# Three small moves in a local-attention and feed-forward kernel: a gate matmul placed behind the transposes of the probabilities, input loads on a semaphore of their own, and GpSimd's first weight halves split over two blocks

## The chip, the cores and the metric

The kernel runs on one core of a Trainium2 chip. The metric is the device time in microseconds of one execution, the median over the runs.

## The reference, cut to what matters

The input is x, 4 batches of 512 tokens with 128 channels. The same stack of six layers, with the same weights, is applied twice, with a global attention between the two:

```python
x = x + 0.5 * ffn_stack(layernorm(x), ...)
x = x + global_attention(layernorm(x), ...)     # 16 heads of 8, sigmoid scores
x = x + 0.5 * ffn_stack(layernorm(x), ...)

# ffn_stack, six layers (16 heads of 64, windows of 32 tokens that look one window back)
for i in range(6):
    x = attn_layer(shift_tokens(x), Wqkv[i], q_scale[i], k_scale[i], Wo[i]) + x
    x = ffn_layer(shift_tokens(x), ln_g[i], ln_b[i], W1[i], b1[i], W2[i], b2[i]) + x

# ffn_layer
xn = (x - mu) / jnp.sqrt(var + 1e-05) * g + bln
hg = xn @ W1 + b1
a, gate = jnp.split(hg, 2, -1)                  # 341 columns each
return a * jax.nn.gelu(gate) @ W2 + b2
```

## The kernel before, in words

The program is a row of blocks: a first block that loads the inputs and turns them so that channels lie on partitions, a norm, the first stack, a norm, the global attention, a norm, the second stack, a norm, and the store. A block ends when all five engines have ended their part of it. Inside a block each engine runs its own list of instructions in the order written, and waits on semaphores for the others.

**The stack.** The work is cut into tiles of 128 tokens, four tiles to a batch, four batches to a layer. The engines' programs call `step` once a tile, with s = 0 to 3 for the place of the tile in its batch. A step holds three tiles at different ages. For tile T (`now`), PE multiplies the input by the query and key weights in four chunks of 512 columns (`project`, L624 to L626: three passes, since the weights and inputs are each split in a high and a low half of 16 bits); ACT squares each chunk for the norm (`squares`, L853), DVE applies the rotary tables (L1023, L1024). For tile T-1 (`one`), PE transposes the normalised queries and keys (`turn_qk`, L648), ACT copies them (`store_qk`, L898), PE makes the scores (L658, L665), and DVE subtracts the row's maximum. For tile T-2 (`two`), ACT takes the exponential (L873), DVE and POOL (GpSimd) divide by the sum (L1070, L1177), PE transposes the probabilities (`turn_prob`, L678), ACT copies them (`store_prob`, L879), PE multiplies them by the values (`outputs`, L692), and ACT copies that out (`store_out`, L886).

The feed-forward part of a batch is spread over the steps of the next two batches. For batch B-2, step s = 1 holds the three gate chunks: `f_gate` (L733, two passes of 512 columns in 32-bit floats; PE), `f_gelu` (L931; ACT), and `f_up` (L738; PE) with `f_gated` (L1093; DVE). `f_gate(B, f)` for f = 1 and 2 waits until ACT has read chunk f-1, since all three use the same PSUM bank. Before the first of the three, ACT loads the table set for gelu (L945), and after the last the one for exponentials (L974). There are 48 such steps, 24 batches in each of the two stacks. In 44 of them all three tiles are there (22 in each stack); the other four lie at the ends of the stacks.

The order of PE in that step is written out in `step`, L756 to L826. Around the change it is: `project` chunk 2, `f_gate(B - 2, 1)`, `turn_prob(T - 2)` in two halves of four transposes, `project` chunk 3, `turn_qk` chunk 2, `outputs(T - 2)`, `f_gate(B - 2, 2)`. Each half of `turn_prob` writes a PSUM bank that also takes the transposes of the queries, so its first transpose waits for ACT's copy of those (`act_k`), and for the division of its probabilities (`dve_pn`, `pool_pn`). ACT's own order in this step (L933 to L982) is: `squares` 0, exponential, table load, gelu 0, `squares` 1, in ten of the 44 steps a piece of the next layer's weights (`high_w`, L909), `store_qk` 0 and 1, `store_prob`, `squares` 2, gelu 1, `squares` 3, `store_qk` 2, `store_out`, `store_qk` 3, gelu 2, table load, and the logarithm and exponential for the norm (L863, L868), on which DVE's L1041 waits.

**The start.** In the first block SP issues 31 loads in a row. The first ten (identity, x, four attention weights, masks, rotary tables, slot signs, selectors) add to one semaphore, `loaded`; DVE (L355) and PE (L362) wait for all ten. SP then goes on with the weights of the first layer. In the norm that follows, ACT also scales and rounds the first layer's weights (`first_high`) and POOL makes six low halves (`first_low`, L321) and four pieces of the scaled table (`scale_table`, L308). The stack's first block then begins with POOL's clearing of two rows (L1262), SP's shifted copy of the input, and POOL's `low_in` (L1192).

Of the kernel before, what the change touches and what calls it, by code (L numbers as in the profile page):

```python
# [21 lines left out]
TILES = SEQ // P  # L22
# [57 lines left out]
def build(nc, x_in, gWq, gWk, gWv, gWo, Wqkv, q_scale, k_scale, Wo, ln_g, ln_b, W1, b1, W2, b2,  # L80
          rope_in, ident_in, mask_in, slot_in, sel_in, out):
    ctx = ExitStack()
    with ctx:
# [4 lines left out]
        ident = sb("ident", [P, P])  # L88
# [72 lines left out]
        def sem(name):  # L161
            return ctx.enter_context(nc.semaphore(name))

        loaded = sem("loaded")
        const_ready = sem("const_ready")

# [96 lines left out]
        x_flat = x_in.rearrange("b (t p) d -> p (b t) d", p=P)  # L263
        n_x = BATCHES * TILES
        xtok = arena[:, 0:n_x * DIM].rearrange("p (t d) -> p t d", d=DIM)
        gw_in = hid[:, 0, :].rearrange("p (k c) -> p k c", k=4)
# [39 lines left out]
        def scale_table(pool, L, s):  # L306
            pool.wait_ge(t_loaded, (L + 1) * (16 * T_DMAS))
            pool.tensor_tensor(table[:, s, :, :], rope[:, s, :, :], qks[:, :, :], ALU.mult).then_inc(pool_tab, 1)  # L308
# [5 lines left out]
                act.wait_ge(act_wst, layer_done(0, 3, 4))  # L314
                act.activation(w_hi[:, c * CH:(c + 1) * CH], w_stage[:, c * CH:(c + 1) * CH], ACT.Copy).then_inc(act_whi, 1)

        def first_low(pool):
            scale_table(pool, 0, 0)
            for c in range(6):
                pool.wait_ge(act_whi, layer_done(0, c, 6))  # L320
                pool.tensor_tensor(w_lo[:, c * CH:(c + 1) * CH], w_stage[:, c * CH:(c + 1) * CH],  # L321
                                   w_hi[:, c * CH:(c + 1) * CH], ALU.subtract).then_inc(pool_wlo, 1)
            for s in range(1, TILES):
                scale_table(pool, 0, s)

        with nc.Block() as block:
            @block.sync
            def _(sp):
                for s, credit in credits.values():
                    if credit:  # L330
                        sp.sem_inc(s, credit)
                sp.dma_start(ident[:, :], ident_in).then_inc(loaded, 16)
                sp.dma_start(xtok, x_flat).then_inc(loaded, 16)
                for i, w in enumerate((gWq, gWk, gWv, gWo)):
                    sp.dma_start(gw_in[:, i, :], w).then_inc(loaded, 16)
                sp.dma_start(maskf[:, :, :], mask_in).then_inc(loaded, 16)
                sp.dma_start(rope[:, :, :, :], rope_in.rearrange("(t p) k d -> p t k d", p=P)).then_inc(loaded, 16)
                sp.dma_start(slot[:, :], slot_in).then_inc(loaded, 16)
                sp.dma_start(sel[:, :, :, :], sel_in).then_inc(loaded, 16)
                stage_weights(sp, 0)  # L340
                load_scales(sp, 0)
                load_out_weights(sp, 0)
                load_ffn_weights(sp, 0)

            @block.gpsimd
            def _(pool):
                pool.memset(mean_w[:, :], 1.0 / DIM)
                pool.memset(ones_w[:, :], 1.0)
                pool.memset(half_neg[:, :], -0.5)
                pool.memset(xsh[:, 0:1], 0.0)  # L350
                pool.memset(f_in[:, 0:1], 0.0).then_inc(const_ready, 1)

            @block.vector
            def _(dve):
                dve.wait_ge(loaded, 160)  # L355
                dve.tensor_scalar(centre_w[:, :], ident[:, :], 1.0 / DIM, None, ALU.subtract)
                dve.tensor_copy(identb[:, :], ident[:, :])
                dve.tensor_copy(maskb[:, :, :], maskf[:, :, :]).then_inc(const_ready, 1)

            @block.tensor  # L360
            def _(pe):
                pe.wait_ge(loaded, 160)  # L362
                for g in range(4):
                    if g >= 2:
                        pe.wait_ge(init_act, g - 1)
                    for i in range(4):
                        last = pe.transpose(tr[g % 2][:, i * P:(i + 1) * P], xtok[:, 4 * g + i, :], ident[:, :])
                    last.then_inc(init_pe, 1)
                pe.wait_ge(init_act, 3)
                for i in range(4):  # L370
                    last = pe.transpose(tr[0][:, i * P:(i + 1) * P], gw_in[:, i, :], ident[:, :])
                last.then_inc(init_pe, 1)

            @block.scalar
            def _(act):
                for g in range(4):
                    act.wait_ge(init_pe, g + 1)
                    act.activation(resid[:, g, :], tr[g % 2][:, :], ACT.Copy).then_inc(init_act, 1)
                act.wait_ge(init_pe, 5)
                act.activation(gwT[:, :, :], tr[0][:, :].rearrange("p (k c) -> p k c", k=4), ACT.Copy)  # L380
                act.activation(veps[:, 0:1], ident[:, 0:1], ACT.Copy).then_inc(init_act, 1)
# [101 lines left out]
        def stack(half):  # L483
# [135 lines left out]
            def pe_program(pe):  # L619
# [8 lines left out]
                def project(T, q, s, c):  # L628

                    pe.wait_ge(*((act_v, tile_done(T - 1, c, 2)) if c < 2 else (dve_rot, tile_done(T, c - 2, 4))))  # L630
                    three_pass(proj[c % 2][:, :], q, slice(s * P, (s + 1) * P),
                               lambda w: w[:, c * CH:(c + 1) * CH]).then_inc(pe_qk, 1)
# [38 lines left out]
                def turn_prob(T, p, followed):  # L671

                    for par in range(2):
                        if followed:
                            pe.wait_ge(act_k, tile_done(T + 1, par, 4))
                        pe.wait_ge(*((dve_pn, tile_done(T)), (pool_pn, tile_done(T)))[par])
                        for i in range(4):
                            last = pe.transpose(tr[par][:, i * P:(i + 1) * P],  # L678
                                                prob[:, p, par, 2 * i:2 * i + 2, :].rearrange("q n k -> q (n k)"), ident[:, :])
                        last.then_inc(pe_tp, 1)  # L680
# [75 lines left out]
                def step(span, L, new_layer, B, L_prev, q, s):  # L756

                    T = B * TILES + s
# [32 lines left out]
                    if now:  # L791
                        if new_layer:
                            weights_ready(L, first, 2)
                        project(T, q, s, 2)
                    if s == 1 and f2:
                        f_gate(B - 2, 1)
                    if two:
                        turn_prob(T - 2, s % 2, one)
                    if now:
                        if new_layer:  # L800
                            weights_ready(L, first, 3)
# [357 lines left out]
            def pool_program(pool):  # L1159
# [30 lines left out]
                def low_in(B, q):  # L1190
                    pool.wait_ge(act_in, batch_done(B))
                    pool.tensor_tensor(in_lo[:, q, :], xsh[:, :], in_hi[:, q, :], ALU.subtract).then_inc(pool_lo, 1)  # L1192
# [69 lines left out]
                pool.memset(vtok[P - WIN:P, TILES - 1, :, :], 0.0).then_inc(v_zeroed, 1)  # L1262
                pool.wait_ge(v_zeroed, half + 1)
                low_in(B_FIRST, 0)
                layer(L0, True, False)
                with pool.Fori(1, DEPTH - 1) as l:
                    layer(l + L0, False, False)
# [339 lines left out]
```

## Time and profile before

| | |
|---|---|
| median of 3 runs | 3753.81 us (3735.99 to 3755.34) |
| the profiled execution | 3746.85 us |
| its span, first to last instruction | 3744.7 us |
| mean granted TensorE clock | 0.960 |
| busy: PE, DVE, ACT, POOL | 3356.3, 2842.1, 2247.6, 2339.7 us |
| first stack begins | about 52 us |

The span is the time from the first to the last instruction; the time of the run lies 2.15 us above it. The busy time of PE is that of matmuls whose ends are modelled, so 90% busy doesn't mean that PE has no room. A wait that the profile puts down to "issue" is one in which the engine waited for nothing that the profile shows.

### The profile page before, as it was taken

The page shows a single profiled execution, that of the slowest core. Times are in us where ns is not written, and L with a number is a line of the kernel's source. Part 1 is how long each engine was busy: PE and PEld are TensorE (multiplying, and loading weights), DVE is VectorE, ACT ScalarE, POOL GpSimd, SP SyncE. Part 2 cuts the span into 40 slices and gives each one's busy share as a digit, 9 for nine tenths or more (in the row PEclk, how much of TensorE's full clock was granted, in tenths as well). Part 3 has the DMA queues.
Part 4 walks back from the last instruction along what each step waited for, and adds up shares of the span by engine and source line. Part 5 has one row for each costly group of instructions (what it writes and reads, how often), then busy time and mean ns, then how long its engine had stood idle before and what let it go on. Part 6 is the DMA issues. An engine that isn't in the chain of part 4 may idle for free. (4 is left out here: it accounts for less than half of the span.)

```text
span 3744.7 us, 153226 instructions
## 1 busy us (share of the span) xinstructions
PE 3356.3 (90%) x61692; PEld 2153.0 (57%) x61692; DVE 2842.1 (76%) x4178; ACT 2247.6 (60%) x4098; POOL 2339.7 (62%) x2167
## 2 busy tenths in 40 slices
PE   5899998998998999996999789999999999999997
PEld 2566665665666666663222466666666666666664
DVE  4888887887887888883332777888888888888883
ACT  3566665665665665662565455666666666666663
POOL 4777676776776677672000666767777777767772
PEclk8999999999999999998999999999999999999998
DMA  3334234334334333220100223333333333323321
GB/s 113 85 79 125 74 90 111 80 86 109 84 82 112 81 83 99 72 76 16 30 1 1 57 75 80 90 83 87 84 81 87 87 78 90 86 70 101 74 75 38
DMA packets 216960, 290.99 MB, mean 78 GB/s; under 512 B 61068, under 2 KB 105864, under 8 KB 215304
## 3 DMA queue, kind: packets, MB, share of 16 engines
q1 hardware_dynamic: 216200, 280.54, 29.1%
q8 instruction: 515, 8.44, 1.0%
q14 instruction: 245, 2.01, 0.2%
HBM read 43.43 MB, written 10.49 MB: 14 GB/s over the span
## 5 line engine op out<-in xcount | busy, mean ns | idle before, releaser
L1165 POOL TENSOR_TENSOR rot<-t 128x512 f32<-128x512 f32 x768 | 974.7, 1273 | 323.5 <-DVE t L1024 315.8
L1171 POOL TENSOR_TENSOR qkn<-rot,rn 128x512 f32<-128x512 f32 x768 | 792.1, 1042 | 164.4 <-DVE rn L1047 161.3
L1023 DVE TENSOR_TENSOR t<-ps,table 128x512 f32<-128x512 f32 x768 | 525.9, 685 | 209.5 <-ACT sq L853 204.8
L1177 POOL TENSOR_TENSOR prob<-prob,rsum 128x512 f32<-128x512 f32 x192 | 296.8, 1546 | 436.1 <-DVE rsum L1066 436.1
L624 PE MATMUL ps<-w_pair,in_hi 128*128 128x512 f16 x1152 | 453.0, 393 | 77.2 <-issue 41.8
L1024 DVE TENSOR_TENSOR t<-ps,table 128x512 f32<-128x512 f32 x768 | 521.7, 679 | 0.0
L853 ACT ACTIVATE sq<-ps 128x512 f32<-128x512 f32 x768 | 443.7, 601 | 120.1 <-PE ps L626 112.6
L692 PE MATMUL sv_all<-pT,arena 64*64 64x32 f32 x24576 | 411.7, 220 | 67.4 <-issue 66.8
L1030 DVE TENSOR_REDUCE n<-sq 128x16 f32<-128x1024 f32 x384 | 463.9, 1208 | 0.0
L625 PE MATMUL ps<-w_pair,in_hi 128*128 128x512 f16 x1152 | 451.3, 392 | 6.1 <-issue 6.1
L859 ACT ACTIVATE arena<-ps 128x512 f32<-128x512 f32 x384 | 227.7, 593 | 380.2 <-PE ps L626 379.0
L648 PE MATMUL ps<-ident,qkn 128*128 128x128 f32 x3072 | 450.8, 277 | 0.7 <-POOL qkn L1171 0.5
L626 PE MATMUL ps<-w_pair,in_lo 128*128 128x512 f16 x1152 | 450.8, 391 | 0.0
L692 PEld LDWEIGHTS sv_all<-pT,arena 64*64 64x64 f32 x24576 | 385.7, 135 | 107.3 <-issue 107.2
L648 PEld LDWEIGHTS ps<-ident,qkn 128*128 128x128 f32 x3072 | 366.3, 142 | 115.5 <-issue 37.2
L706 PE MATMUL ps<-oT,wo_sb 128*128 128x256 f32 x1536 | 379.8, 391 | 4.1 <-issue 4.0
L665 PE MATMUL sv_all<-kT,qT 64*32 64x64 f32 x24576 | 307.6, 229 | 73.6 <-issue 73.3
L886 ACT ACTIVATE oT<-sv_all 128x512 f32<-128x512 f32 x384 | 208.4, 595 | 260.4 <-PE sv_all L692 260.4
L665 PEld LDWEIGHTS sv_all<-kT,qT 64*32 64x32 f32 x24576 | 265.2, 107 | 160.5 <-issue 160.4
L879 ACT ACTIVATE pT<-ps 128x512 f32<-128x512 f32 x384 | 211.5, 596 | 224.9 <-PE ps L678 224.4
L706 PEld LDWEIGHTS ps<-oT,wo_sb 128*128 128x128 f32 x1536 | 293.8, 197 | 57.0 <-issue 11.7
L1054 DVE TENSOR_REDUCE smax<-sv_all 128x16 f32<-128x1024 f32 x192 | 234.2, 1220 | 109.5 <-PE sv_all L665 107.3
(125 smaller groups left out, 5102.0 us busy)
## 6 DMA issues: line engine op xcount, KB each, us to landing
arena<-arena SPq DMA_DIRECT2D x1152, 128.0 KB, 2.4
arena<-arena SPq DMA_DIRECT2D x768, 64.0 KB, 2.0
w_pair<-w_split SPq DMA_DIRECT2D x44, 256.0 KB, 5.1
w_stage<-in_L_ffn_Wqkv SPq DMA_DIRECT2D x6, 1536.0 KB, 8.4
w_split<-split SPq DMA_DIRECT2D x30, 256.0 KB, 2.8
wo_sb<-in_L_ffn_Wo SPq DMA_DIRECT2D x12, 512.0 KB, 4.1
xsh<-xs SPq DMA_DIRECT2D x48, 128.0 KB, 2.6
f_in<-xs SPq DMA_DIRECT2D x48, 128.0 KB, 2.2
```

Source lines behind the costliest of these rows:

```text
L624: pe.matmul(dst, in_hi[:, q, cols], wcols(w_hi), start=True, stop=False)
L625: pe.matmul(dst, in_hi[:, q, cols], wcols(w_lo), start=False, stop=False)
L626: return pe.matmul(dst, in_lo[:, q, cols], wcols(w_hi), start=False, stop=True)
L648: last = pe.transpose(tr[c % 2][:, i * P:(i + 1) * P], qkn[:, 0, c, i * P:(i + 1) * P], ident[:, :])
L665: last = pe.matmul(sv[par][w * WIN:(w + 1) * WIN, pair * KEYS:(pair + 1) * KEYS], qT[r, p, pair, w * WIN:(w + 1) * WIN], kT[r, p, pair, w ...
L692: last = pe.matmul(sv[half_of][par * DH:(par + 1) * DH, j * P + w * WIN:j * P + (w + 1) * WIN], vw[r, v, w, j * P + par * DH:j * P + (par ...
L706: last = pe.matmul(fa[:, 0:2 * P], wo_sb[:, c, :], oT[:, c, cols], start=c == 0, stop=c == PAIRS - 1)
L1023: dve.tensor_tensor(t1[:, b, :].rearrange("p (h d) -> p h d", d=DH), src, cos, ALU.mult)
L1024: dve.tensor_tensor(t2[:, b, :].rearrange("p (h k d) -> p h k d", k=2, d=hd), halves, sin, ALU.mult).then_inc(dve_rot, 1)
L1030: dve.tensor_reduce(n2[:, 2 * h:2 * h + 2, :], sq[:, 2 * h:2 * h + 2, :].rearrange("p c (h d) -> p (c h) d", d=DH), axis=AX.X, op=ALU.add) ...
L1165: pool.tensor_tensor(rot[:, c, :], t1[:, c % 2, :], t2[:, c % 2, :], ALU.add).then_inc(pool_add, 1)
L1171: pool.tensor_tensor(qkn[:, 0, c, :].rearrange("p (h d) -> p h d", d=DH), rot[:, c, :].rearrange("p (h d) -> p h d", d=DH), rn[:, c, :].un ...
```

## The change

It does three things. On PE, `f_gate(B - 2, 1)` moves from before `turn_prob` to behind it. In the first block, the loads of the identity, of x and of the four attention weights add to a new semaphore `x_loaded`, for which alone PE waits; DVE waits for both semaphores. In the first norm, POOL makes four low halves and then one piece of the table; the other two low halves and three pieces come in the stack's first block, behind `low_in`.

```diff
+        x_loaded = sem("x_loaded")
         loaded = sem("loaded")
...
-        def first_low(pool):
-            scale_table(pool, 0, 0)
-            for c in range(6):
+        def first_low(pool, cs=range(4), tiles=(0,)):
+            for c in cs:
                 pool.wait_ge(act_whi, layer_done(0, c, 6))
                 pool.tensor_tensor(w_lo[:, c * CH:(c + 1) * CH], w_stage[:, c * CH:(c + 1) * CH],
                                    w_hi[:, c * CH:(c + 1) * CH], ALU.subtract).then_inc(pool_wlo, 1)
-            for s in range(1, TILES):
+            for s in tiles:
                 scale_table(pool, 0, s)
...
-                sp.dma_start(ident[:, :], ident_in).then_inc(loaded, 16)
-                sp.dma_start(xtok, x_flat).then_inc(loaded, 16)
+                sp.dma_start(ident[:, :], ident_in).then_inc(x_loaded, 16)
+                sp.dma_start(xtok, x_flat).then_inc(x_loaded, 16)
                 for i, w in enumerate((gWq, gWk, gWv, gWo)):
-                    sp.dma_start(gw_in[:, i, :], w).then_inc(loaded, 16)
+                    sp.dma_start(gw_in[:, i, :], w).then_inc(x_loaded, 16)
...
-                dve.wait_ge(loaded, 160)
+                dve.wait_ge(x_loaded, 96)
+                dve.wait_ge(loaded, 64)
...
-                pe.wait_ge(loaded, 160)
+                pe.wait_ge(x_loaded, 96)
...
+                    if two:
+                        turn_prob(T - 2, s % 2, one)
                     if s == 1 and f2:
                         f_gate(B - 2, 1)
-                    if two:
-                        turn_prob(T - 2, s % 2, one)
...
                 low_in(B_FIRST, 0)
+                if half == 0:
+                    first_low(pool, (4, 5), range(1, TILES))
                 layer(L0, True, False)
```

All lines below the first edit lie one to three lines further down in the changed file (L733 is L734 there, L678 is L679). The order of PE around the gate matmul in a step with s = 1, before:

```order
L624 MATMUL ps<-w_pair,in_hi 128x512 [waits dve_rot]
L625 MATMUL ps<-w_pair,in_hi 128x512
L626 MATMUL ps<-w_pair,in_lo 128x512
L733 MATMUL ps<-sqd,w_sb 128x512 [waits act_gelu]
L678 MATMUL ps<-ident,prob 128x128 [waits dve_pn,act_k]
L678 MATMUL ps<-ident,prob 128x128 x3
L678 MATMUL ps<-ident,prob 128x128 [waits pool_pn,act_k]
L678 MATMUL ps<-ident,prob 128x128 x3
L624 MATMUL ps<-w_pair,in_hi 128x512 [waits dve_rot]
L625 MATMUL ps<-w_pair,in_hi 128x512
```

and with the change:

```order
L625 MATMUL ps<-w_pair,in_hi 128x512 [waits dve_rot]
L626 MATMUL ps<-w_pair,in_hi 128x512
L627 MATMUL ps<-w_pair,in_lo 128x512
L679 MATMUL ps<-ident,prob 128x128 [waits dve_pn,act_k]
L679 MATMUL ps<-ident,prob 128x128 x3
L679 MATMUL ps<-ident,prob 128x128 [waits pool_pn,act_k]
L679 MATMUL ps<-ident,prob 128x128 x3
L734 MATMUL ps<-sqd,w_sb 128x512 [waits act_gelu]
L625 MATMUL ps<-w_pair,in_hi 128x512 [waits dve_rot]
L626 MATMUL ps<-w_pair,in_hi 128x512
```

The gate matmul (L733, then L734) has gone from before the eight transposes to behind them; the wait for ACT's first gelu goes with it, and no other row moves. The order of POOL over the end of the first norm and the beginning of the first stack, before:

```order
L441 TENSOR_TENSOR rall<-vall,half_neg 128x16 [waits ln_dve]
L308 TENSOR_TENSOR table<-rope,qks 128x256 [waits t_loaded]
L321 TENSOR_TENSOR w_pair<-w_stage,w_pair 128x512 [waits act_whi] x6
L308 TENSOR_TENSOR table<-rope,qks 128x256 [waits t_loaded] x3
L398 UNCONDITIONAL_BRANCH
L1280 UNCONDITIONAL_BRANCH [waits barrier_Pool_Activation_PE_DVE_SP_gather]
L1262 MEMSET arena 32x1024
L1192 TENSOR_TENSOR in_lo<-xsh,in_hi 128x512 [waits act_in,v_zeroed]
L1165 TENSOR_TENSOR rot<-t 128x512 [waits dve_rot,pool_qkn] x4
```

and with the change:

```order
L442 TENSOR_TENSOR rall<-vall,half_neg 128x16 [waits ln_dve]
L321 TENSOR_TENSOR w_pair<-w_stage,w_pair 128x512 [waits act_whi] x4
L309 TENSOR_TENSOR table<-rope,qks 128x256 [waits t_loaded]
L399 UNCONDITIONAL_BRANCH
L1283 UNCONDITIONAL_BRANCH [waits barrier_Pool_Activation_PE_DVE_SP_gather]
L1263 MEMSET arena 32x1024
L1193 TENSOR_TENSOR in_lo<-xsh,in_hi 128x512 [waits act_in,v_zeroed]
L321 TENSOR_TENSOR w_pair<-w_stage,w_pair 128x512 [waits act_whi] x2
L309 TENSOR_TENSOR table<-rope,qks 128x256 [waits t_loaded] x3
L1166 TENSOR_TENSOR rot<-t 128x512 [waits dve_rot,pool_qkn] x4
```

Two low halves (L321) and three pieces of the table have gone behind `low_in`'s subtraction, ahead of the first rotary addition (L1165, then L1166); the first piece of the table now comes behind the low halves.

## Rows read from the trace of the kernel before

**Rows 1.** Waits, whole span: engine line, released by, us in total, times, longest us.

```profile
PE ps L733 <- ACT gel L931: 29.7, 42, 3.8
...
DVE ya L1041 <- ACT y L868: 47.8, 50, 2.2
...
PE sv_all L692 <- issue: 66.8, 57, 2.1
```

**Rows 2.** Timeline, one step s = 1: start us, us, instruction, [idle before it].

```profile
883.87 1.02 PE L733 MATMUL ps<-sqd,w_sb 128*128 128x512 f32 x2
...
884.73 1.02 PE L738 MATMUL ps<-sqd,w_sb 128*128 128x512 f32 x2
...
887.73 0.69 ACT L931 ACTIVATE gel<-ps,b_sb 128x512 f32<-128x512 f32 x1
...
888.12 1.55 POOL L1177 TENSOR_TENSOR prob<-prob,rsum 128x512 f32<-128x512 f32 x1 [1.80 <-DVE rsum L1066]
...
888.31 0.59 ACT L853 ACTIVATE sq<-ps 128x512 f32<-128x512 f32 x1
...
888.47 1.12 PE L733 MATMUL ps<-sqd,w_sb 128*128 128x512 f32 x2 [0.55 <-ACT gel L931]
888.79 1.09 ACT L898 ACTIVATE qT<-ps 128x512 f32<-128x512 f32 x2
...
889.44 1.15 PE L678 MATMUL ps<-ident,prob 128*128 128x128 f32 x8
...
890.19 1.09 ACT L879 ACTIVATE pT<-ps 128x512 f32<-128x512 f32 x2 [0.32 <-PE ps L678]
890.42 0.38 PE L624 MATMUL ps<-w_pair,in_hi 128*128 128x512 f16 x1
...
891.60 2.07 PE L692 MATMUL sv_all<-pT,arena 64*64 64x32 f32 x128
891.64 0.70 ACT L931 ACTIVATE gel<-ps,b_sb 128x512 f32<-128x512 f32 x1
...
893.79 1.08 ACT L886 ACTIVATE oT<-sv_all 128x512 f32<-128x512 f32 x2 [0.47 <-PE sv_all L692]
...
898.30 0.19 DVE L1041 TENSOR_TENSOR ya<-y 128x32 f32<-128x32 f32 x1 [0.88 <-ACT y L868]
```

**Rows 3.** Timeline of PE: outputs of the first and last of the 20 with a stall.

```profile
407.16 0.31 PE L692 MATMUL sv_all<-pT,arena 64*64 64x32 f32 x6 [1.11 <-issue]
...
3565.91 0.55 PE L692 MATMUL sv_all<-pT,arena 64*64 64x32 f32 x23 [1.63 <-issue]
```

**Rows 4.** Timeline, first block and first norm: SP's last issue, PE, POOL, DVE.

```profile
25.63 0.43 SPq L293 DMA_DIRECT2D vec<-in_L_ffn_b  x1
...
26.50 6.36 PE L451 MATMUL ps<-resid,mean_w 128*128 128x512 f32 x8 [6.08 <-PEq L326]
...
40.97 8.51 POOL L321 TENSOR_TENSOR w_pair<-w_stage,w_pair 128x512 f16<-128x512 f32 x6
...
46.16 2.47 DVE L425 TENSOR_TENSOR xs<-xs,ps 128x512 f32<-128x512 f32 x4
...
49.44 2.08 POOL L308 TENSOR_TENSOR table<-rope,qks 128x256 f32<-128x256 f32 x3
```

**Rows 5.** Timeline, first tile of the stack: POOL and DVE.

```profile
60.55 2.50 POOL L1165 TENSOR_TENSOR rot<-t 128x512 f32<-128x512 f32 x2 [3.73 <-DVE t L1024]
...
62.62 0.68 DVE L1023 TENSOR_TENSOR t<-ps,table 128x512 f32<-128x512 f32 x1
```

**Rows 6.** Windows: us, busy (count) of PE, PEld, DVE, ACT, POOL, granted clock, DMA.

```profile
912.23:914.88 2.65, 2.65 (x135) 1.78 (x134) 2.58 (x6) 1.35 (x4) 1.28 (x1) 1.00 0.49 111
930.20:934.11 3.91, 3.91 (x135) 2.15 (x136) 3.01 (x7) 1.06 (x3) 2.97 (x3) 0.64 0.01 4
998.85:1000.66 1.81, 0.00 (x2) 0.00 (x1) 0.94 (x1) 0.00 (x0) 1.81 (x2) 1.00 0.16 23
1001.30:1004.70 3.40, 3.40 (x9) 1.94 (x8) 2.52 (x3) 1.43 (x3) 2.79 (x4) 0.50 0.11 21
```

## The prediction, made before the change was run

> **What bounds the kernel now.** I read the waits first, then the timeline of one step, then the start. Over the whole span PE stands idle 29.7 us before a gate matmul, 42 times, until ACT has finished a gelu [rows 1]. DVE waits 47.8 us in 50 pieces at L1041 for ACT's exponential [rows 1]; there are 48 steps with s = 1, so this wait is nearly one to each of them, and marks the step in which ACT, with two table loads and three gelus more, is late. The question is what makes ACT late there.
>
> The timeline of one such step tells it [rows 2]. ACT ends gelu 0 at 887.73 + 0.69 = 888.42. The gate matmul starts at 888.47, and PE had been idle 0.55 us before it. ACT meanwhile squares (888.31) and copies two turned queries from 888.79 on, 1.09 us for the two, so the first is out at about 889.35 and the second at 889.88. The transposes of the probabilities need those copies; they start at 889.44, and PE shows no idle time before them. So **the gate matmul sits in a gap** that is there anyway: from the end of gelu 0 until the first copy is out, about 0.95 us. After that ACT waits for PE: 0.32 us before the copies of the probabilities, 0.47 us before the copies of the outputs. Then come the last copy, gelu 2, the table load and the two small activations, without a longer pause, and DVE's L1041 at 898.30 has waited 0.88 us for them [rows 2]. The chain is ACT (gelu 0, squares, copies), PE (transposes, project 3, outputs), ACT (output copies to the exponential), DVE.
>
> **The change, part by part.**
>
> *The gate matmul.* It removes and adds nothing: two passes of 512 columns change place. What they take of PE is read where they stand packed, from 883.87 to the next matmul at 884.73: **0.86 us** [rows 2]. At the old place they cost nothing, since the transposes behind them start 0.09 us after the copy they need (889.44 against about 889.35). At the new place the transposes can't start earlier by more than that 0.09, for the copy comes no sooner; the second half waits for the copy at 889.88 and for POOL's division, which ends at 888.12 + 1.55 = 889.67. PE is therefore idle from 887.92 (888.47 less 0.55) until about 889.4, and pays 0.86 us behind the transposes, at 890.42, where project 3 stands now. Who waits for what comes later? Gelu 1 starts at 891.64 behind ACT's own work; the gate would now be done at about 890.42 + 1.12 = 891.54, just in time. The outputs start at 892.46 in place of 891.60, and ACT, which waits for them already at 893.79, waits 0.86 longer. All that follows on the chain moves with it, and nothing of the step before is relieved. Lower bound 0 us for a step, upper bound 0.86; I take the upper in a step in which PE runs through.
>
> *Stalls that may swallow it.* PE also has idle time that nothing in the profile explains: 66.8 us in 57 pieces inside or before the outputs' matmuls [rows 1]. Stepping through the timeline, I count 20 of the 44 full steps s = 1 with such a pause of over a microsecond inside the outputs, always in the same two batches of a layer; the first is 1.11 us, the last 1.63 us [rows 3]. They look like instructions arriving late. If what they wait for was asked for before PE reached the outputs, it arrives at the same time as before, and a PE that comes 0.86 us later finds 0.86 us less of pause. I take that for these 20 steps, because ACT's releases, which the sequencer follows, don't move; cost 0. In the other 24 steps there is no pause to swallow it: 24 x 0.86 = **20.6 us**. The bounds are 0 and 44 x 0.86 = 37.8.
>
> The Trainium skill (Runtime: NRT & Kernel Launch, Instruction fetch mechanics) says that the next block of instructions is fetched while the current one executes, and that crossing a block's end is mostly hidden. Taken at its word it leaves no pause to swallow anything, which is the second rival below; the pauses of 1.11 and 1.63 us [rows 3] speak against "hidden" here, though no row shown says when the fetch was asked for.
>
> *The clock.* PE's idle time before the transposes becomes one piece of about 0.55 + 0.95 = 1.5 us instead of 0.55. Near such pieces the granted clock can fall: PE did nothing from 998.85 to 1000.66, and from 1001.30 the granted clock was 0.50, the level of 1.2 GHz [rows 6]. What a fall costs is seen by the same 135 matmuls of one step's second half: 2.65 us at clock 1.00, 3.91 us at 0.64 [rows 6], so 1.26 us. Bounds for 44 steps: 0 and 55 us. The idle piece is shorter than the 1.81 us of the row, so I take a fall in about one step of ten, 4 or 5 x 1.26, **5 us**.
>
> *The separate semaphore.* PE can begin some microseconds earlier in the first block. It gains nothing: that block lasts until SP has issued its last load, at 25.63 + 0.43 = 26.06, and PE's first matmul of the next block follows at 26.50, after 6.08 us of idle time [rows 4]. DVE waits for both semaphores and is as before. Cost and gain 0; the cover is gone only if SP's issues shrink by over 6 us.
>
> *The low halves.* POOL ends the first norm at 49.44 + 2.08 = 51.52, DVE at 46.16 + 2.47 = 48.63 [rows 4]. A low half takes 8.51 / 6 = 1.42 us, a piece of the table 2.08 / 3 = 0.69. Without two halves and three pieces POOL ends about 4.9 us earlier, at 46.6, and DVE's end sets the block's: a gain of 2.9. The 4.9 us return in front of the first rotary addition, where POOL is idle 3.73 us now [rows 5]. The addition comes 1.2 us late, ends at 60.55 + 1.25 + 1.2 = 63.0 by the old count, and DVE's third rotary, which needs it and starts at 62.62, is 0.4 us late [rows 5]. Net **-2.5 us**, between -2.9 and -1.7 (the whole 1.2 lost).
>
> **Sum**, against the profiled execution's 3746.85 us: + 20.6 + 5 - 2.5 = 3770, which is 0.6% above it. The median of the three runs, 3753.81, lies 7 us above that execution and the lowest 11 us below, so I leave the sum where it is. A difference of 0.5%, 19 us, is about what a measurement of this kernel can tell from no change; the forecast lies just beyond.
>
> **The rivals.**
> 1. *Nothing is swallowed.* What the 20 pauses wait for is asked for by PE's own progress; then they move with it and all 44 steps pay: 3746.85 + 37.8 + 5 - 2.5 = **3787**. For it: the pauses stand at nearly the same matmul each time. Against: they differ by half a microsecond for the same code [rows 3].
> 2. *All is swallowed (the other side: not slower).* In the other 24 steps the delayed work also runs into later pauses of the same kind, whose ends don't move. Each would have to lose 0.86 us before DVE's next wait. Then only the start and the clock are left: 3746.85 - 2.5 + 5 = **3749**. It decides as soon as the share of steps that pay falls under about 20 of 44 (20 x 0.86 + 2.5 = 19.7). For it: 66.8 us of unexplained idle time before one line alone [rows 1]. Against: in the step shown there is none between the gate and L1041.
> 3. *The clock falls in most steps.* 44 x 1.26 = 55, with 20.6 and -2.5: **3820**. Against: the idle piece is shorter than the one in the row.
> 4. *Faster by more than 19 us.* The transposes could only start 0.09 us earlier, 4 us over 44 steps, and the start gives at most 2.9; only a luckier fall of the pauses and the clock gives the rest. About 3725.
>
> **Chances.** The forecast's case 0.45, rival 1 0.22, rival 2 0.22, rival 3 0.07, rival 4 0.04. The forecast's case lies on the bound, a little over it: of its 0.45 I count 0.29 slower, 0.16 within. Slower by over 0.5%: 0.29 + 0.22 + 0.07 = 0.58. Within: 0.16 + 0.22 = 0.38. Faster: 0.04. The range takes in rival 2 but for its lower tail, and rival 1 with 10 us for the clock and the base: 3745 to 3797. The forecast's own range is 3758 to 3782.
>
> **What would show it.** In the changed profile the gate matmul should follow the transposes without idle time, the transposes should wait about 1.5 us for ACT's copy, and ACT's wait before the output copies should be 1.3 us in place of 0.47 in steps like the one shown, and unchanged in the 20 with a pause. The 29.7 us of idle time before L733 should shrink to what gates 0 and 2 wait, and appear before the transposes. The stack should begin near 49 us. The forecast is wrong if ACT's copies start sooner, if the pauses keep their length, or if clock levels of 0.50 stand at every s = 1.

## The result, and the profile after

| | before | changed |
|---|---|---|
| median of 17 runs each, us | 3749.26 | 3766.43 |
| lowest to highest, us | 3735.99 to 3758.15 | 3751.97 to 3784.48 |
| ratio, 95% interval | | 1.0055, 1.0043 to 1.0068 |
| span of the profiled execution, us | 3744.7 | 3778.7 |
| mean granted clock of it | 0.960 | 0.953 |

The change makes the kernel 20.6 us slower (0.0055 x 3749.26; 16 to 26 by the interval), a little over the 0.5% that separates it from no change. The ratios here are those on record; they differ a little from the quotient of the two medians. The profiled execution of the changed kernel, 3780.74 us, lies 14 us above its median, so a total taken from the two traces would be too large. I compare single steps instead.

The waits of the changed kernel, whole span (engine, line, released by: us in total, times, longest us):

```profile
ACT oT L887 <- PE sv_all L693: 283.7, 192, 3.9
...
PE ps L679 <- ACT qT L899: 72.1, 44, 2.2
...
DVE ya L1042 <- ACT y L869: 51.2, 51, 2.6
...
PE sv_all L693 <- issue: 50.0, 51, 2.1
...
PE ps L734 <- ACT gel L932: 1.6, 2, 0.8
```

Line numbers from L163 on are one higher than before. The 29.7 us that PE was idle before the gate matmul [rows 1] are 1.6; in their place PE is idle 72.1 us before the transposes, once in each of the 44 full steps (3.7 us in 10 pieces before). The unexplained pauses at the outputs shrank from 66.8 us [rows 1] to 50.0.

The same step as in [rows 2], in the changed kernel. Its gelu 0 ends at 897.82 + 0.69 = 898.51, so times are 10.09 us later at equal pace:

```profile
897.82 0.69 ACT L932 ACTIVATE gel<-ps,b_sb 128x512 f32<-128x512 f32 x1
...
898.88 1.09 ACT L899 ACTIVATE qT<-ps 128x512 f32<-128x512 f32 x2
899.53 1.15 PE L679 MATMUL ps<-ident,prob 128*128 128x128 f32 x8 [1.52 <-ACT qT L899]
...
900.52 1.02 PE L734 MATMUL ps<-sqd,w_sb 128*128 128x512 f32 x2
...
901.38 0.38 PE L625 MATMUL ps<-w_pair,in_hi 128*128 128x512 f16 x1
...
902.56 2.07 PE L693 MATMUL sv_all<-pT,arena 64*64 64x32 f32 x128
...
904.75 1.09 ACT L887 ACTIVATE oT<-sv_all 128x512 f32<-128x512 f32 x2 [1.34 <-PE sv_all L693]
...
909.26 0.19 DVE L1042 TENSOR_TENSOR ya<-y 128x32 f32<-128x32 f32 x1 [0.89 <-ACT y L869]
```

The transposes start where they did (899.53 less 10.09 is 889.44). The gate follows them without idle time and takes its 901.38 - 900.52 = 0.86 us there. PE's work behind it, ACT's copy of the outputs and all down to DVE's L1042 are 0.86 to 0.87 us late. So it is in most steps without a pause: of the 19 in which the clock does not fall, the row maximum of the scores (L1055 on DVE, the end of the step that I measure by) comes 0.83 to 0.87 us later than before in 16, in the others 1.01, 1.01 and 0.39.

A step with a pause in the outputs does not pay. Its outputs and ACT's copy of them, before:

```profile
750.81 1.04 PE L692 MATMUL sv_all<-pT,arena 64*64 64x32 f32 x56
...
753.50 0.66 PE L692 MATMUL sv_all<-pT,arena 64*64 64x32 f32 x28 [1.66 <-issue]
...
754.26 1.08 ACT L886 ACTIVATE oT<-sv_all 128x512 f32<-128x512 f32 x2 [2.40 <-PE sv_all L692]
```

and changed, 8.80 us later by the end of gelu 0 (746.43 and 755.23):

```profile
762.30 0.66 PE L693 MATMUL sv_all<-pT,arena 64*64 64x32 f32 x28 [0.80 <-issue]
...
763.05 1.09 ACT L887 ACTIVATE oT<-sv_all 128x512 f32<-128x512 f32 x2 [2.40 <-PE sv_all L693]
```

The pause ends at the same place in the step (762.30 less 8.80 is 753.50), and is 0.86 us shorter. ACT's copy starts 0.01 us from where it did. The Trainium skill (Runtime: NRT & Kernel Launch, Instruction fetch mechanics) calls the crossing of a block of instructions mostly hidden; these pauses, which end behind the fetch of such a block (shown with the experiments), are not hidden.

In some steps the longer idle time is followed by a lower clock. The changed kernel, timeline of PE:

```profile
3187.51 1.15 PE L679 MATMUL ps<-ident,prob 128*128 128x128 f32 x8 [2.04 <-ACT qT L899]
...
3188.49 1.58 PE L734 MATMUL ps<-sqd,w_sb 128*128 128x512 f32 x2
...
3190.29 0.63 PE L626 MATMUL ps<-w_pair,in_hi 128*128 128x512 f16 x1
```

and its windows (us, busy (count) of PE, PEld, DVE, ACT, POOL, granted clock, DMA):

```profile
3190.00:3193.40 3.40, 3.40 (x92) 2.33 (x94) 3.16 (x6) 1.88 (x3) 2.47 (x2) 0.67 0.02 5
3193.40:3198.00 4.60, 4.60 (x117) 2.73 (x113) 2.02 (x4) 3.27 (x5) 1.27 (x1) 1.00 0.01 4
```

After 2.04 us of idle time the gate takes 1.58 us in place of 1.02, and a pass of `project` 0.63 in place of 0.38: part of the stretch ran at 0.50, the level of 1.2 GHz. This step's row maximum comes 2.51 us later than before, not 0.87, so the fall costs 1.64 us. Among the 24 unpaused steps that happens in five (those with gelu 0 ending at 200.0, 271.4, 2647.8, 2917.1 and 3186.5). The idle pieces before the transposes are not all of the foretold 1.5 us. In the 72 unpaused steps of the three traces in which their gate is moved (this one, the gate alone, the 24 alone) ten falls stand behind 22 pieces of 1.87 to 2.05 us, and none behind the 50 pieces of at most 1.73 us. The length alone does not decide it: of the eight falls that follow this idle time in the paused steps of other traces, two stand behind pieces of 1.66 us.

The start, changed (POOL, DVE):

```profile
37.19 2.91 POOL L442 TENSOR_TENSOR rall<-vall,half_neg 128x16 f32<-128x16 f32 x1 [35.98 <-DVE vall L415]
40.06 5.83 POOL L321 TENSOR_TENSOR w_pair<-w_stage,w_pair 128x512 f16<-128x512 f32 x4
...
46.37 2.47 DVE L426 TENSOR_TENSOR xs<-xs,ps 128x512 f32<-128x512 f32 x4
...
49.34 0.95 POOL L1263 MEMSET arena<- 32x1024 f32 x1 [2.31 <-POOLq L399]
...
56.57 0.69 DVE L1024 TENSOR_TENSOR t<-ps,table 128x512 f32<-128x512 f32 x1 [7.73 <-ACT sq L854]
...
58.56 2.50 POOL L1166 TENSOR_TENSOR rot<-t 128x512 f32<-128x512 f32 x2
```

DVE now ends the norm. The stack begins at 49.34, and POOL is no longer idle before its first rotary addition: its own table pieces stand there, and the addition starts 1.99 us behind DVE's first rotary instruction, in place of 1.49.

### The profile page after: what moved, and what is told of

Same layout as the page of the kernel before. It is cut to its first block and busy times, and to the rows that moved or that the text cites. A ratio compares the mean times of both kernels' runs of the same rounds, so it can differ in the third digit from the quotient of the medians.

```text
span 3778.7 us, 153227 instructions
## 1 busy us (share of the span) xinstructions
PE 3370.1 (89%) x61692; PEld 2163.8 (57%) x61692; DVE 2842.9 (75%) x4178; ACT 2252.7 (60%) x4098; POOL 2341.3 (62%) x2167
## 5 line engine op out<-in xcount | busy, mean ns | idle before, releaser
L1166 POOL TENSOR_TENSOR rot<-t 128x512 f32<-128x512 f32 x768 | 975.5, 1274 | 325.4 <-DVE t L1025 317.3
L1055 DVE TENSOR_REDUCE smax<-sv_all 128x16 f32<-128x1024 f32 x192 | 234.1, 1219 | 112.6 <-PE sv_all L666 109.0
```

The source lines that it names most:

```text
L1166: pool.tensor_tensor(rot[:, c, :], t1[:, c % 2, :], t2[:, c % 2, :], ALU.add).then_inc(pool_add, 1)
```

## The experiments

Nine kernels were timed, three of them twice, each beside runs of the kernel before on the same chip. Ratios are to those runs.

**Which part costs: the gate alone, the start alone.** The first moves only the gate matmul, the second only the rest.

```diff
@@ step @@
                         project(T, q, s, 2)
-                    if s == 1 and f2:
-                        f_gate(B - 2, 1)
                     if two:
                         turn_prob(T - 2, s % 2, one)
+                    if s == 1 and f2:
+                        f_gate(B - 2, 1)
```

> The kernel before with the one edit on PE: the second gate matmul behind the transposes of the probabilities in all 48 steps. Theory (0.86 us of PE behind the transposes, paid in the 24 full steps without a stall in the outputs, swallowed in the 20 with one, plus a few clock falls): 23 us over the kernel before, ratio 1.006, between the changed kernel's ratio and 0.001 above it. Rival (the start part costs or gains something of size): the ratio differs from the changed kernel's 1.0055 by more than 0.002.

Measured: 3760.41 us against 3741.49, ratio 1.0044 (1.0025 to 1.0063).

> The changed kernel with the gate matmul back at its old place; the separate semaphore and the moved low halves stay. Theory: 2.5 us faster than before, ratio 0.9993, the stack's first block beginning near 49.3 us, the first block of all ending at the same time although PE starts 2 to 3 us earlier in it. Rival (the low halves behind low_in delay the pipeline's filling as much as they save): ratio 1.000 and the first layer ending no earlier.

Measured: 3746.52 us, ratio 1.0009 (0.9992 to 1.0026). The gate carries the loss. The start neither gains nor loses anything that this comparison can tell.

**Which steps pay.** The 20 steps with a pause are the ones that come from the second and third of the four `body` calls inside PE's loop over the layers, so one flag on `body` splits the steps. All instructions stay the same in number; only the order differs.

```diff
@@ step @@
-                    if s == 1 and f2:
+                    if s == 1 and f2 and not behind:
                         f_gate(B - 2, 1)
                     if two:
                         turn_prob(T - 2, s % 2, one)
+                    if s == 1 and f2 and behind:
+                        f_gate(B - 2, 1)
@@ the 20 steps with a pause; the other kernel has the opposite flags @@
-                    body(STEADY, L, L * BATCHES + 1, False, L, 1)
+                    body(STEADY, L, L * BATCHES + 1, False, L, 1, True)
...
-                        body(STEADY, L, L * BATCHES + 2 * j, False, L, 0)
+                        body(STEADY, L, L * BATCHES + 2 * j, False, L, 0, True)
```

> The kernel before with the gate matmul moved only in the second and third batch body of the layer loop, the 20 steps that have a stall inside their outputs. Theory (the stall swallows the 0.86 us): 0 to 4 us slower, ratio 1.000 to 1.001, and the stall about 0.86 us shorter at the same end. Rival (every moved step pays): 20 x 0.86 = 17 us, ratio 1.0046.

Measured: 3735.05 us against 3741.49, ratio 0.9980 (0.9963 to 0.9997). Not only free, but faster: more than the theory gave.

> The kernel before with the gate matmul moved in all other steps, 24 full ones and the four at the ends. Theory: all of the cost is here, 24 x 0.86 = 21 us and some clock falls, ratio 1.0055 to 1.0065. Rival (every moved step pays its share of the measured 23 us): 24/44 of it, 12.5 us, ratio 1.0033.

Measured: 3778.15 us, ratio 1.0084 (1.0059 to 1.0110). All the loss is in the 24 steps without a pause (the four steps at the ends of the stacks moved with them), 31 us of it (22 to 41), above the 1.0065 that the theory allowed. In its trace the stretches from gelu 0 to the row maximum of these 24 steps add up to 286.0 us, before to 258.4: 27.6 us, of which 20.6 are the gate and the rest is four falls of the clock. The rival that each moved step pays alike, 1.0033, lies outside the interval. The two effects together, -8 and +31 us, leave 23, and the gate alone measured 16 (9 to 24), so within the intervals they add up.

**Doubling the cost.** Three kernels issue the gate matmul a second time, with the same result in the same bank: twice in the gap before the transposes; once in the gap and once behind; twice behind. Each puts a copy into every step s = 1.

```diff
@@ twice behind @@
-                    pe.matmul(fa[0:n, :], w1_sb[:, HID + o:HID + o + n], xg[:, :], start=True, stop=True).then_inc(pe_gate, 1)
+                    for _ in range(copies):
+                        last = pe.matmul(fa[0:n, :], w1_sb[:, HID + o:HID + o + n], xg[:, :], start=True, stop=True)
+                    last.then_inc(pe_gate, 1)
...
-                    if s == 1 and f2:
-                        f_gate(B - 2, 1)
                     if two:
                         turn_prob(T - 2, s % 2, one)
+                    if s == 1 and f2:
+                        f_gate(B - 2, 1, 2)
```

> The kernel before with the gate matmul made twice at its old place, in front of the transposes of the probabilities (same result, the semaphore after the second). It adds 0.86 us where only one copy fits in the gap. Theory: the transposes start 0.85 us later (0.35 in the ten steps with a piece of weights), ACT's copies of the probabilities too, and with them what releases the sequencer, so the stalls move along and nothing is swallowed: 34 x 0.85 + 10 x 0.35 = 32 us slower, ratio 1.0087. Rival (a stall swallows any delay of PE before it): 24 steps pay, 18 us, ratio 1.005. Rival (the gap is longer than I read): no change.

Measured: 3793.59 us against 3751.57, ratio 1.0117 (1.0098 to 1.0135).

> The kernel before with the gate matmul at its old place and a second time behind the transposes (same result, the semaphore after the second). The gap stays filled, and PE has the same work behind the transposes as in the moved version. Theory (the time of PE behind the transposes is what costs): as with the gate moved alone, 16 to 23 us slower, ratio 1.0044 to 1.006, and fewer falls of the clock than there. Rival (the longer idle piece and the clock are what costs): ratio 1.000 to 1.002.

Measured: 3782.19 us, ratio 1.0084 (1.0066 to 1.0101).

> The kernel before with the gate matmul twice behind the transposes and none in the gap (same result, the semaphore after the second). Theory: the 24 steps pay 2 x 0.86 each, 41 us; in the 20 others the stall of 1.1 to 2.1 us swallows the first 0.86 and part of the second, some 4 us in all; with the clock 45 to 55 us slower, ratio 1.012 to 1.015. Rival (the cost does not grow with PE's time there): ratio 1.006.

Measured: 3800.82 us, ratio 1.0130 (1.0111 to 1.0149).

Two of the three lie above their theory, and their totals do not price a gate. The traces show that the pauses moved. The third batch of a layer had no pause before, the copy of its outputs starting at 2366.39, with gelu 0 ending at 2361.01:

```profile
2364.20 2.07 PE L692 MATMUL sv_all<-pT,arena 64*64 64x32 f32 x128
...
2366.39 1.08 ACT L886 ACTIVATE oT<-sv_all 128x512 f32<-128x512 f32 x2 [0.47 <-PE sv_all L692]
```

With the gate twice in the gap (gelu 0 ends at 2369.31) it has one:

```profile
2376.57 0.24 PE L692 MATMUL sv_all<-pT,arena 64*64 64x32 f32 x1 [1.27 <-issue]
...
2376.91 1.09 ACT L893 ACTIVATE oT<-sv_all 128x512 f32<-128x512 f32 x2 [1.90 <-PE sv_all L692]
```

The first batch in turn lost its pause: its steps in the second stack, 13.2 to 15.5 us from gelu 0 to the row maximum before, take 11.26. Outside these steps a pause stands before the transposes of the queries and keys that the kernel before did not have. The waits of the kernel with the gate twice in the gap, whole span:

```profile
PE ps L648 <- issue: 21.5, 10, 3.8
```

The three traces are 20.7, 9.6 and 35.9 us longer than the one before in the 44 stretches from gelu 0 to the row maximum, and 33, 31 and 32 us longer in all the rest, where only the gates of the four end steps were touched. All unexplained pauses of PE together barely grew (213.9 us before; 224.7, 211.6 and 195.6 us), so that it is the new places of the pauses which make the rest longer is likely, not shown. A kernel with instructions added is therefore not a clean price for the ones it adds. A single unpaused step still is. From the end of gelu 0 to the row maximum, the shortest such step of each trace:

| gate matmuls | us to the row maximum |
|---|---|
| one in the gap (before) | 10.46 |
| two in the gap | 11.20 |
| one behind the transposes (changed) | 11.32 |
| one in the gap, one behind | 11.31 |
| two behind | 12.18 |

One behind costs 0.86, the second behind 0.86 again, and one in the gap is free beside one behind. A second one in the gap costs 0.74, so the gap has some 0.12 us left beside the first, where I had read 0.09. With one copy in each place the gap is filled and no fall of the clock stands in an unpaused step, and the step still costs as much as with the gate behind alone: the price is PE's time behind the transposes, not the idle time before them, and the rival of that kernel (1.000 to 1.002) is out.

**The best of both.** The gate behind in the 20 steps with a pause, ahead in the others, and the new start.

> The start of the change (separate semaphore, two low halves later) with the gate matmul moved only in the 20 steps with a stall, the one combination that the runs so far suggest could be faster than the kernel before. Theory: start -2.5 us, the 20 moved steps 0: ratio 0.9993. Rival (the moved 20 gain, as their run of 0.998 says): -2.5 - 7 us, ratio 0.9975.

Measured: 3732.74 us against 3751.57, ratio 0.9957 (0.9940 to 0.9974). Faster than the kernel before, and by more than its parts. That called for the same three kernels again, side by side on another chip, with GpSimd's half of the start by itself.

> The start alone, the same text as the run start_only (1.0009 there, interval 0.9992 to 1.0026). If the start gives the 2.5 us that its timeline shows and nothing else, 0.9993. If the clock that it ran at (0.951 in that one profile against 0.960) belongs to it, 1.0009 or above again.

Measured: 3739.54 us against 3743.56, ratio 0.9996 (0.9980 to 1.0011).

> GpSimd's half of the start alone: four low halves and one tile's scale before the first norm, the rest behind it; the input loads stay on the one semaphore. Theory (the semaphore gains nothing): the same time as the whole start, so within 0.001 of the run start_again, 0.9993 by the 2.5 us of the timeline. Rival (the earlier first matmuls and the waits that go with them cost something): this one faster than start_again by over 0.0015.

Measured: 3737.32 us, ratio 0.9982 (0.9966 to 0.9999). It differs from the whole start by 0.0014, under the 0.0015 that I had set, so the rival isn't borne out, nor excluded.

> The gate behind the transposes in the twenty stalled steps alone, as in the run moved_20 (0.998 there, interval 0.9963 to 0.9997). By the theory that the stall swallows the shift and nothing is won, 1.000. If the small gain was real, 0.998 again.

Measured: 3733.88 us, ratio 0.9978 (0.9964 to 0.9991). The gain is real: both intervals lie below 1.

> Both together, as in the run moved_20_start (0.9957 there, interval 0.994 to 0.9974). If the two parts add up, the product of the ratios of start_again and moved_20_again: 0.9993 by the timeline, 0.9973 if the gain of moved_20 is real. If 0.9957 comes again with the parts at 0.999 and above, the two together do something that neither does alone.

Measured: 3734.79 us, ratio 0.9973 (0.9960 to 0.9987), and the product of the parts is 0.9996 x 0.9978 = 0.9974. So the parts add up, and the 0.9957 of the first time was probably a lucky draw; the two intervals overlap. This version is 10 us faster than the kernel before, and, by the two ratios to that kernel, some 30 faster than the changed one.

**Where the gain of the 20 steps comes from.** The traces have it. I cut each of the 20 steps at ACT's copy of the outputs, which begins when the pause is over, and summed each part over the 20 steps of a trace, with the time at a granted clock of 0.50 in the second part. The three kernels with a gate matmul added are left out:

| gate in the 20 steps | kernel | gelu 0 to the copy, us | copy to row maximum, us | of that at 0.50, us |
|---|---|---|---|---|
| ahead | before | 144.1 | 132.4 | 20.0 |
| ahead | start alone, twice | 144.3, 142.0 | 137.3, 135.0 | 34.6, 18.4 |
| ahead | low halves alone | 145.5 | 139.0 | 36.4 |
| ahead | the other 24 moved | 142.2 | 135.2 | 16.4 |
| behind | gate alone | 144.2 | 125.5 | 0.0 |
| behind | changed | 144.2 | 127.8 | 0.0 |
| behind | the 20 moved, twice | 142.4, 143.2 | 128.3, 127.5 | 0.0, 0.0 |
| behind | the 20 moved and start, twice | 144.8, 147.4 | 124.9, 124.9 | 0.0, 0.0 |

Up to the copy the means are 143.6 and 144.4: of 20 x 0.86 = 17.2 us the pauses swallow all but 0.8. Behind the copy they are 135.8 and 126.5, and the groups don't overlap: 9.3 us are gained there. Behind the pause the clock fell to 0.50 in 38 of 100 steps with the gate ahead, and in none of 120 with the gate behind. In eight of those 120 it fell ahead of the copy instead, which the first part holds. So 8.5 us net are gained inside these steps, as much as the two timed runs gave in all (0.20% and 0.22% are 7.5 and 8.2 us). One pair shows how. The gate ahead (the kernel that moves the other 24; gelu 0 ends at 468.16), PE, ACT, DVE, and a window (us, busy (count) of PE, PEld, DVE, ACT, POOL, granted clock, DMA):

```profile
475.23 0.66 PE L692 MATMUL sv_all<-pT,arena 64*64 64x32 f32 x28 [1.65 <-issue]
475.81 2.00 PE L733 MATMUL ps<-sqd,w_sb 128*85 128x512 f32 x2
475.98 1.09 ACT L888 ACTIVATE oT<-sv_all 128x512 f32<-128x512 f32 x2 [2.38 <-PE sv_all L692]
...
483.88 1.23 DVE L1056 TENSOR_REDUCE smax<-sv_all 128x16 f32<-128x1024 f32 x1 [1.39 <-PE sv_all L665]
```

```profile
475.80:479.20 3.40, 3.40 (x11) 1.67 (x9) 0.77 (x2) 1.50 (x3) 1.27 (x1) 0.50 0.00 0
```

The same step of the changed kernel (gelu 0 ends at 475.53):

```profile
477.08 1.15 PE L679 MATMUL ps<-ident,prob 128*128 128x128 f32 x8 [2.18 <-ACT qT L899]
...
482.59 0.65 PE L693 MATMUL sv_all<-pT,arena 64*64 64x32 f32 x28 [0.78 <-issue]
483.18 1.09 PE L734 MATMUL ps<-sqd,w_sb 128*85 128x512 f32 x2
483.34 1.09 ACT L887 ACTIVATE oT<-sv_all 128x512 f32<-128x512 f32 x2 [2.38 <-PE sv_all L693]
...
489.64 1.22 DVE L1055 TENSOR_REDUCE smax<-sv_all 128x16 f32<-128x1024 f32 x1 [1.11 <-PE sv_all L666]
```

```profile
483.10:486.50 3.40, 3.40 (x20) 1.60 (x14) 1.09 (x3) 2.75 (x5) 1.27 (x1) 1.00 0.02 5
```

ACT's copy starts 7.82 and 7.81 us after gelu 0. With the gate ahead the pause is 1.65 us, the granted clock behind it 0.50, and gate 2 takes 2.00 us; with the gate behind the pause is 0.78, the clock stays at 1.00, and the same two passes take 1.09. From the copy to the row maximum it is 7.90 us against 6.30. The move takes idle time out of the pause and puts it before the transposes, where in these 20 steps a lower clock followed more rarely: in the 8 of 120, against 38 of 100. That the clock makes the difference rests on eleven traces and on the durations in them; no kernel changed the clock by itself.

**What ends the pauses.** The traces hold this too. Their table of DMA packets has a queue that carries instructions, in packets of 16 KB; before (packets, MB, share of 16 engines):

```profile
q8 instruction: 515, 8.44, 1.0%
```

Laid beside the timeline, packet by packet, 1555 of the 1658 unexplained pauses of PE in the eleven traces end 1.1 to 1.8 us behind the landing of one, a place in which a moment taken at random lies in one case of ten. Inside the outputs of the 20 steps it is all 211 pauses, at 1.18 to 1.61 us. In the pair of steps shown first, the packet starts at 751.02 us and lands at 752.17 before, and starts at 759.79 and lands at 761.01 in the changed kernel; less 8.80 that is 750.99 and 752.21. Over all steps it starts 4.14 us behind the end of gelu 0 with the gate ahead (100 steps) and 4.16 with the gate behind (120). The queue bears no engine's name; that these packets are PE's is read from this match. So PE waits there for instructions, and they are fetched at the same moment although PE comes to the outputs 0.86 us later: that is why the pause keeps its end. With the gate twice in the gap, where the transposes and ACT's copies of them come later, the packet of the paused fourth batches starts at 4.97 us (4.70 to 5.32) in place of 4.11, and the pause is not shorter (1.30 to 2.02 us, before 1.11 to 1.72), as was expected of that kernel. What the start of a packet waits for was not tried.

**The start, in the timelines.** The totals can't tell 2.5 us, but the block's rows repeat to 0.02 us. From POOL's `rall` in the norm to DVE's first rotary, the kernel before:

```profile
37.41 2.91 POOL L441 TENSOR_TENSOR rall<-vall,half_neg 128x16 f32<-128x16 f32 x1 [36.20 <-DVE vall L414]
...
59.06 0.69 DVE L1023 TENSOR_TENSOR t<-ps,table 128x512 f32<-128x512 f32 x1 [10.44 <-ACT sq L853]
```

the start alone, second time:

```profile
38.82 2.91 POOL L442 TENSOR_TENSOR rall<-vall,half_neg 128x16 f32<-128x16 f32 x1 [37.61 <-DVE vall L415]
...
58.21 0.69 DVE L1024 TENSOR_TENSOR t<-ps,table 128x512 f32<-128x512 f32 x1 [7.75 <-ACT sq L854]
```

and GpSimd's half alone:

```profile
38.16 2.91 POOL L440 TENSOR_TENSOR rall<-vall,half_neg 128x16 f32<-128x16 f32 x1 [36.95 <-DVE vall L413]
...
57.55 0.69 DVE L1022 TENSOR_TENSOR t<-ps,table 128x512 f32<-128x512 f32 x1 [7.76 <-ACT sq L852]
```

That is 21.65 us before and 19.39 in both others: 2.26 us gained, all of it by GpSimd's half. The stack's first POOL instruction (L1262, then L1263) comes 14.41 us behind `rall` before and 12.15 in the changed kernel, so the whole gain is there at the block's start. What the semaphore moves lies ahead of `rall`, which starts at 36.89 to 38.50 in six traces with one semaphore for all loads, and at 35.74 to 38.82 in five with two: no difference. PE does begin earlier with two (12.54 us changed, 15.71 before), but its first matmul of the norm stays with SP's last issue: 26.29 behind 25.84 changed, 26.50 behind 26.06 before.

## Why the prediction was right

The forecast was + 23.1 us over its base; measured are + 20.6 (16 to 26). By its steps:

- *The gate costs 0.86 us where PE runs through.* Right, to the hundredth: 901.38 - 900.52, and 10.46 to 11.32 at the row maximum of the shortest step. The idle time before the transposes (1.52 for the 1.5 foretold) and ACT's wait before the output copies (1.34 for 1.3) are those of the text.
- *The 20 paused steps swallow it.* The mechanism is right: the pause keeps its end and gives up 0.86 us (17.2 - 0.8 us in all). The rival that all 44 steps pay would have made moving the 20 alone cost 17 us; it gained 8. The rival that all is swallowed falls with the 24 steps, which cost 31 us. The first rival's reason, that PE's own progress asks for what the pauses wait for, fails as well: the packet starts 4.14 and 4.16 us behind gelu 0 with the gate ahead and behind. The text's guess of instructions that arrive late is borne out by the packets. That they are asked for by way of ACT's releases fits the later packets of the kernel with the gate twice in the gap, but no kernel varied that alone.
- *The clock, + 5 us.* Here the sum was mis-sized on both sides, and the errors nearly cancel. I took idle time before the transposes as a pure addition, 4 or 5 falls. It brought five in the changed kernel, four where the 24 alone were moved and one where the gate alone was moved, about as foretold; but a fall costs 1.64 to 1.69 us (13.02 and 13.07 against 11.38 in the steps of the same kind), not the 1.26 read from a stretch that the lower clock covered only in part. So the five falls of the changed kernel are some 8 us. Timed, the 24 steps cost 31 us (22 to 41), by the trace of that kernel 27.6, where the sum had 20.6 + 5 = 25.6. What I missed is the other sign: in the 20 paused steps, which I costed at nothing, the clock used to fall behind the pause, and no longer does. That is the -8 us, and the step of the text that failed ("cost 0"). That the total came out right although this term was at nothing is in part luck.
- *The start, -2.5 us.* The timeline gives -2.26 at DVE's first rotary. Two errors cancel in it. The stack begins 2.26 us earlier and not 2.9, as DVE ends the norm 0.43 us later behind `rall` (11.65 for 11.22, by 46.37 + 2.47 and 46.16 + 2.47). And DVE's third rotary instruction loses nothing of that, where I had 0.4: it comes 22.93 us behind `rall`, before 25.21. POOL's addition is 0.50 us late, not 1.2. Further on, at the first row maximum, it is 39.5 to 40.6 us from `rall` in six traces with GpSimd's half split, and 41.7 to 42.9 in five without, so some 2.4. The semaphore's 0 is right as well. In the times no kernel with this part alone shows it clearly: 1.0009, 0.9996, and 0.9982 with an interval that just ends below 1 (0.9999).
- *The chances.* The ratio lies on the bound, as the text had it: 1.0055, with an interval that reaches from within 0.5% to over it.

With the sizes measured, the sum is + 31 - 8 - 2.4 = + 21, the measured one. The first term is known to some 10 us and the second to 5 or 6, and the gate alone, timed, gave 16, so that the sum meets the measured time to the microsecond is luck.

## What to carry to other kernels

Before moving work out of an engine's way, see whether it stands in a gap that is there in any order: the gate matmul filled the time that the transposes wait for the copies, and behind them it cost its full length. Where an engine shows pauses with no releaser, find out whether their end stays put when the engine comes later; if so, work can be put ahead of them for nothing, and the right order may differ from one copy of the code to the next. Leave the number of instructions alone in such an experiment, since adding one moves the pauses. And look for the packets that carry instructions: here they told what the profile had called a wait for nothing.

## What the runs showed that I had not expected

- Pauses of PE that the profile puts down to "issue" move when instructions are added. One more gate matmul in each step s = 1 (two passes, 0.86 us) took the pause away from the first batch of a layer of the second stack and gave one to the third, which went from 10.52 to 13.74 us in the step shown.
- A pause can cost more than its length. Behind pauses of 1.65 us and the like the granted clock fell to 0.50 in 38 of 100 steps, and behind the same pauses, 0.86 us shorter, in none of 120. With the fall, the stretch from the copy to the row maximum took 6.63 to 8.03 us, without it 6.14 to 6.86, but for six steps of 5.12 to 5.14 in which the clock had fallen ahead of the copy and the later pause, before the scores, was gone. How idle time is spread over a step matters, not its sum alone.
- Single executions of one kernel spread by 0.7% (3729 to 3757 us in 27 runs of the kernel before). Over those runs the time falls by 2.5 us for each 0.001 of mean granted clock, with a correlation of -0.67 (1.9 us and -0.60 in 35 runs on the other chip), so much of the spread goes with the clock. Moving the 20 raised that mean from 0.9577 to 0.9600 (12 runs), and from 0.9585 to 0.9598 on the other chip.
